# Two mixtures of experts in a four-layer block: products turned, the gate as a column, logits kept

## The edit

In `m1` the down-products are turned: the relu output is held and W2 is streamed, so the result is tokens by features. The gate is one column per expert, used with the addition into X in one VectorE operation per batch. The bias b2 comes from one product of the gates with b2's rows, and the last expert's result lies in two banks of PSUM. In `m2` VectorE copies the logits to memory (`CTT`), the maxima over groups are taken from there, and the exponentials of the output weights come behind the experts. The experts' down-products are turned too, two experts at a time on the two halves of the rows of a bank, 48 products, with the bias bd from a product with a selection matrix; the weighted sums stand behind all experts. The gain norm_g is applied to the tokens ahead of the slots. The second hidden half is made twice on VectorE, in f32 and in f16.

```diff
 # TensorE, m1
-                            mm(bank((4, 0)[(e - 1) % 2]), W2[:, e - 1, c, :], HID[:, c, :], start=(c == 0),
-                               stop=(c == 3)).then_inc(sem["m1_dn_ps"], 1)
+                            for h in range(2):
+                                k = (0, 3)[h] if e == E1 else (4, 0)[(e - 1) % 2]
+                                for b in (2 * h, 2 * h + 1):
+                                    last = mm(bank(k, N * b, N * b + N), HID[:, c, N * b:N * b + N], W2[:, e - 1, c, :],
...
+                                if h or (e, c) == (E1, 3):
+                                    last.then_inc(sem["m1_dn_ps"], 1)
...
-                                mm(bank(1 + k % 3), SEL[:, k:k + 1].to_broadcast([2 * E1, 128]), CWT[:, :], start=True,
-                                   stop=True).then_inc(sem["m1_cb_ps"], 1)
-                    if s == M1N - 2:
-                        after("acc", E1 - 1)
-                        flip(5, ACC).then_inc(sem["m1_y_ps"], 1)
+                                last = mm(bank(2, N * b, N * b + N), CWT[:, N * b:N * b + N], B2R, start=True, stop=True)
+                            last.then_inc(sem["m1_b2_ps"], 1)
 # VectorE, m1
-                        dve.scalar_tensor_tensor(dst, bank((4, 0)[e % 2]), vec("b2", e), CBC[:, e % 4, :],
-                                                 ALU.add, ALU.mult).then_inc(sem["m1_t"], 1)
+                            for b in range(NB):
+                                last = dve.scalar_tensor_tensor(x[:, b, :], bank((4, 0)[e % 2], N * b, N * b + N), GATES[:, b, e:e + 1],
+                                                                x[:, b, :], ALU.mult, ALU.add)
+                            last.then_inc(sem["m1_acc"], 1)
 # VectorE, m2
+                def kept(k):
+
+                    dve.tensor_copy(CTT[:, k, :, :], bank4(LOGITS[k % 4])).then_inc(sem["m2_lc"], 1)
...
+                def slots_low(k):
+
+                    after("sh", k + 1)
+                    dve.scalar_tensor_tensor(SLS[:, 2 * k:2 * k + 2, 1, :], bank(SLOTS[k % 2]).rearrange("p (a n) -> p a n", a=2),
+                                             vec("norm_b"), SLS[:, 2 * k:2 * k + 2, 0, :], ALU.add, ALU.subtract).then_inc(sem["m2_sl"], 1)
...
+                    times(HTS[e % 4][:, 1, 0, :], e, 1).then_inc(sem["m2_hid"], 1)
...
+                    if 7 <= e < 15:
+                        k = e - 7
+                        dve.tensor_tensor(CTT[:, k, :, :], bank4(2), CTT[:, k, :, :], ALU.add).then_inc(sem["m2_lm"], 1)
 # ScalarE, m2: exponentials, turned_even, slots_high ahead of the experts, then
+                for k in range(8):
+                    weights(k)
+                    if k == 1:
+                        slots_out(6)
+                    if k == 5:
+                        slots_out(7)
 # TensorE, m2
-                        for c in range(2):
-                            last = thrice(bank(6, 0, 256), WDS[:, f, :], F2, 128 * c, HTS[f % 2][:, c, :, :], c == 0, c == 1)
-                        last.then_inc(sem["m2_dn_ps"], 1)
+                    mm(dst, SEL2[:, k, :], BDX.unsqueeze(1).to_broadcast([2 * E2, NB, D]), start=True, stop=False)
+                    after("low", 4 * k + 4)
+                    for c in range(2):
+                        for w, h in ((0, 0), (0, 1), (1, 0)):
+                            for b in range(NB):
+                                for a in range(2):
+                                    e = 2 * k + a
+                                    last = mm(dst[SL2 * a:SL2 * a + SL2, D * b:D * b + D], HTS[e % 4][:, c, h, SL2 * b:SL2 * b + SL2],
+                                              WDS[:, e, F2 * w + D * c:F2 * w + D * c + D], start=False, stop=(c == 1 and w == 1 and b == NB - 1))
...
-                            mm(dst, SET[:, 128 * k:128 * k + 128], MHT[:, :, :], start=True, stop=False)
-                            mm(dst, ONB[:, :], NMT[0:2, 0:T], start=False, stop=True).then_inc(sem["m2_l_ps"], 1)
...
+                for k in range(8):
+                    after("ctt", k + 1)
+                    after("es", k + 1)
+                    after("one", k + 1)
+                    for b in range(NB):
+                        at = (D + 1) * (b % 2)
+                        last = mm(bank(2 + b // 2, at, at + D + 1), CTT[:, k, b, :], ES[:, k, b, :],
+                                  start=(k == 0 and b % 2 == 0), stop=(k == 7 and b % 2 == 1))
+                    last.then_inc(sem["m2_cm_ps"], 1)
```

More of the change, by code:

```diff
@@ L88 @@
 per("my", xn=NB)
[L89 to L93, removed]
+per("m1", xx=1, xn_ps=1, xht=2, xlo=1, sc_ps=1, top=19, e2=1, cw_ps=1, cwt=1, b2_ps=1, ring=4 * E1,
+    up_ps=4 * E1, dn_ps=4 * E1 + 1, acc=E1, done=NB)
+per("m2", xpt=1, mg=1, lt_ps=8, lc=8, mxs=7, ex=8, rz=8, ed=8, pd_ps=8, pd_even=4, pd_odd=4, sl_ps=8, sh=8, sl=8,
+    gu_ps=2 * E2, gelu=2 * E2, ht=2 * E2, high=E2, hid=E2, low=2 * E2, dn_ps=8, one=8, es=8,
+    turn_ps=2, less=3, nmt=1, l_ps=1, lm=8, ctt=8, cm_ps=8, done=1)
 per("m3", xx=1, xpt=3, xlo=1, ds_ps=1, top=7, up_ps=2 * E3,
@@ L153, in build @@
         sem = semaphores("", PER)
-        loaded = semaphores("loaded_", ("x", "ct", "early", "rows", "c", "keep", "mid", "tiny", "mask", "late", "select",
+        loaded = semaphores("loaded_", ("x", "ct", "early", "rows", "c", "keep", "mid", "tiny", "mask", "late", "select", "half",
                                         "w1", "w2", "bounce0", "bounce1"))
@@ L187, in build @@
         LAT = sb("LAT", [128, N_LATE])
[L188 to L192, removed]
+        ROW = sb("ROW", [128, BROADCAST * D + 2])
+        BC = ROW[:, 0:BROADCAST * D].rearrange("p (k d) -> p k d", d=D)
+        GATE = ROW[:, BROADCAST * D:BROADCAST * D + 1]
+        SCALE2 = ROW[:, BROADCAST * D + 1:BROADCAST * D + 2]
+        BQ0, BK0, BV0, BP0, BO2, BV3, BO3, NG2 = range(8)
         def early(name):
@@ L416, in _ @@
             rstd(a1, "a1", 0)
-            pool.wait_ge(loaded["rows"], 16)
+            pool.wait_ge(loaded["rows"], 32)
             pool.wait_ge(sem["a1_xn"], NB)
@@ L511, in m1, with after @@
                         pool.tensor_tensor(X[:, :, :], X[:, :, :], AN[:, :, :], ALU.add).then_inc(sem["m1_xx"], 1)
+                        own = (IDN[0:2 * E2, E2 * i:E2 * i + E2].unsqueeze(2).to_broadcast([2 * E2, E2, SL2]) for i in range(2))
+                        pool.tensor_tensor(SEL2.rearrange("p k (a n) -> p (k a) n", a=2), *own, ALU.add).then_inc(by("sel2"), 1)
             def m2():
                 v = turn("m2")
+                def after(name, k=1):
+                    pool.wait_ge(sem["m2_" + name], v("m2_" + name, k))
@@ L515, in m2 @@
                 rstd(v, "mn")
[L516 to L534, removed]
@@ new lines, in m2 @@
+                for e in range(E2):
+                    for j in range(2):
+                        after("hid" if j else "high", e + 1)
+                        dst = HTS[e % 4][:, j, :, :]
+                        pool.tensor_tensor(dst[:, 1, :], HT[e % 2][:, j, :], dst[:, 0, :], ALU.subtract).then_inc(sem["m2_low"], 1)
+                    if e % 2 == 1:
+                        k = e // 2
+                        after("gu_ps", min(4 * k + 6, 2 * E2))
+                        pool.memset(ES[:, k, :, D:D + 1], 1.0).then_inc(sem["m2_one"], 1)
@@ L734, in m1 @@
                             act.wait_ge(sem["m1_cw_ps"], v("m1_cw_ps", 1))
[L735 to L741, removed]
+                            copy(CWT, bank(3, 0, T, E1), "m1_cwt")
             def m2():
@@ L746, in after @@
                     act.wait_ge(sem["m2_" + name], v("m2_" + name, k))
[L747 to L760, removed]
+                act.wait_ge(sem["mn_xh_ps"], v("mn_xh_ps", 1))
@@ new lines, in m2, with exps @@
+                act.activation(MHT[:, :, :], bank4(0), ACT.Identity, bias=vec("norm_b"),
+                               scale=vec("norm_g")).then_inc(sem["m2_xpt"], 1)
+                def exps(k):
+                    after("lc", k + 1)
+                    if k >= 5:
+                        after("pd_ps", k - 4)
+                    for b in range(NB):
+                        last = act.activation(ED[k % 5][:, b, :], bank(LOGITS[k % 4], 128 * b, 128 * b + 128), ACT.Exp,
+                                              bias=NM2[:, k, b:b + 1], accum_out=ZZ2[:, k, b:b + 1])
+                    last.then_inc(sem["m2_ex"], 1)
@@ new lines, in turned_even, with slots_high @@
+                def turned_even(k):
+                    after("pd_ps", k + 1)
+                    if k >= 2:
+                        after("sl_ps", k - 1)
+                    copy(PD[0][:, :, :], bank4(TURNED), "m2_pd_even")
+                def slots_high(k):
+                    after("sl_ps", k + 1)
+                    act.activation(SLS[:, 2 * k:2 * k + 2, 0, :], bank(SLOTS[k % 2]).rearrange("p (a n) -> p a n", a=2),
+                                   ACT.Identity, bias=vec("norm_b")).then_inc(sem["m2_sh"], 1)
@@ new lines, in m2, with slots_out @@
```

(210 more changed lines are left out.)

276 lines of the change are left out of this document (89 added, 187 removed).

## The program it belongs to

```python
def _L1_ffn_ref(x, Wg, gamma, beta, W1, b1, W2, b2):      # E, K, D, F = 8, 2, 128, 512
    scores = xf @ Wg
    w, idx = jax.lax.top_k(scores, K)
    w = jax.nn.softmax(w, axis=-1)
    ...
    h = jax.nn.relu(jnp.einsum('end,edf->enf', normed, W1) + b1[:, None, :])
    out = jnp.einsum('enf,efd->end', h, W2) + b2[:, None, :] + xf[None, :, :]
    cw = jnp.sum(w[..., None] * jax.nn.one_hot(idx, E, dtype=w.dtype), axis=1)
    y = jnp.einsum('ne,end->nd', cw, out)

def _L2_ffn_ref(x, norm_g, norm_b, slot_g, slot_b, scale, slot_embeds, Wg, bg, Wu, bu, Wd, bd):
    # E, S, F = 16, 64, 256
    x = _layernorm(x, norm_g, norm_b)
    se = _layernorm(slot_embeds, slot_g, slot_b) * scale
    logits = jnp.einsum('bnd,esd->bnes', x, se)
    dispatch = jax.nn.softmax(logits, axis=1)
    combine = jax.nn.softmax(logits.reshape(x.shape[0], x.shape[1], -1), axis=-1)
    slots = jnp.einsum('bnd,bnes->besd', x, dispatch)
    gate = jax.nn.gelu(jnp.einsum('besd,edf->besf', slots, Wg) + bg[None, :, None, :], approximate=False)
    up = jnp.einsum('besd,edf->besf', slots, Wu) + bu[None, :, None, :]
    eout = jnp.einsum('besf,efo->beso', gate * up, Wd) + bd[None, :, None, :]
    return jnp.einsum('bns,bso->bno', combine, eout)
```

## Baseline

| what | value |
| --- | --- |
| median of 3 runs | 349.34 us (349.27 to 353.03) |
| span of the profiled execution, slowest core | 347.1 us |
| spans of the 8 cores | 342.8 to 347.1 us |
| TensorE products | 292.5 us, 84% of the span |
| VectorE | 209.7 us, 60% |
| ScalarE | 195.5 us, 56% |
| GpSimd | 127.7 us, 37% |

### Its profile

The page is one execution under the profiler, slowest core; times in us unless marked ns, Lnnn a source line. Parts: engine busy times, 40 slices in busy tenths (PEclk is TensorE's granted clock), DMA queues, the critical chain, the costliest instruction groups (busy, mean ns, idle before and its releaser), DMA issues.

```text
span 347.1 us, 5915 instructions; the slowest of 8 cores (342.8 to 347.1 us)
## 1 busy us (share of the span) xinstructions
PE 292.5 (84%) x2222; PEld 184.6 (53%) x2222; DVE 209.7 (60%) x515; ACT 195.5 (56%) x415; POOL 127.7 (37%) x133
## 2 busy tenths in 40 slices
PE   2978698779999996989877978699987779799993
PEld 2745255434343342536743754588974458555663
DVE  2497854474768766566547872333324574658996
ACT  2221232736969881466717968687871488245652
POOL 3406184071000001137423753454542058036563
PEclk9985689999999999999569999999999855589999
DMA  7991000051256640000000000000000000000000
GB/s 231 324 333 55 1 0 1 2 165 77 72 182 216 222 157 2 0 3 2 2 1 0 2 1 2 0 2 0 2 2 2 0 2 2 2 0 2 0 4 32
DMA packets 3364, 18.26 MB, mean 53 GB/s; under 512 B 639, under 2 KB 895, under 8 KB 1799
## 3 DMA queue, kind: packets, MB, share of 16 engines
q1 hardware_dynamic: 3191, 17.63, 15.2%
q10 hardware_dynamic: 144, 0.25, 0.2%
HBM read 17.61 MB, written 0.26 MB: 51 GB/s over the span
## 4 chain that ended last, share of the span: by engine, by line
PE 52%; DVE 20%; ACT 13%; issue 6%; POOL 4%; DMA 4%; SPq 0%; DVEq 0%; ACTq 0%; POOLq 0%
PE PS L1753 5%; PE PS L1376 3%; ACT MA L787 3%; DVE MA L1099 2%; DMA AA<-in_split 2%; PE PS L1882 2%; PE PS L1879 2%; PE PS L1878 2%; PE PS L1380 2%; POOL MA L470 2%; PE PS L1382 2%; PE PS L1381 2%; PE PS L1866 2%; PE PS L1643 2%; DMA EAR<-in_early 2%
## 5 line engine op out<-in xcount | busy, mean ns | idle before, releaser
L404 POOL TENSOR_TENSOR ARS<-AVE,EXPO 128x4 f32<-128x4 f32 x8 | 8.5, 1062 | 78.7 <-DVE AVE L872 78.7
L500 POOL TENSOR_TENSOR MA<-MA 120x1024 f16<-120x1024 f32 x12 | 26.2, 2188 | 28.1 <-ACT MA L691 28.0
L1753 PE MATMUL PS<-MA,W 128*128 128x512 f32 x64 | 32.3, 594 | 0.0
L1099 DVE TENSOR_REDUCE MA<-PS 128x4 f32<-128x480 f32 x32 | 19.5, 652 | 9.8 <-PE PS L1609 9.7
L714 ACT ACTIVATE MA<-PS,B1P 128x512 f32<-128x512 f32 x32 | 22.0, 686 | 5.4 <-PE PS L1747 3.3
L543 POOL TENSOR_TENSOR MA<-MA 128x512 f16<-128x512 f32 x16 | 18.5, 1159 | 16.5 <-ACT MA L829 16.5
L1376 PE MATMUL PS<-SELX 128*128 128x512 f16 x78 | 23.1, 436 | 1.3 <-ACT SET L641 1.3
L554 ACT ACTIVATE MA<-PS 128x512 f32<-128x512 f32 (+3 forms) x37 | 16.2, 456 | 13.8 <-PE PS L1592 7.4
L554 ACT ACTIVATE ANT<-PS 128x256 f32<-128x256 f32 (+2 forms) x15 | 6.4, 427 | 30.8 <-PE PS L1566 13.4
L685 ACT ACTIVATE MA<-PS 120x1024 f32<-120x1024 f32 x16 | 16.4, 1026 | 6.6 <-PE PS L1643 6.4
L1237 DVE SCALAR_TENSOR_TENSOR MA<-PS,BUS,MA 128x256 f32<-128x256 f32 x16 | 7.7, 484 | 18.4 <-ACT MA L764 18.4
(11 more groups left out here) (377 smaller groups left out, 929.1 us busy)
## 6 DMA issues: line engine op xcount, KB each, us to landing
AA<-in_split SPq DMA_DIRECT2D x9, 1024.0 KB, 5.0
W<-in_w SPq DMA_DIRECT2D x2, 2048.0 KB, 19.1
MA<-in_mid SPq DMA_DIRECT2D x1, 1216.0 KB, 9.6
SELX<-in_select SPq DMA_DIRECT2D x1, 512.0 KB, 17.1
ROW<-in_rows SPq DMA_DIRECT2D x1, 449.0 KB, 6.5
EAR<-in_early SPq DMA_DIRECT2D x1, 384.0 KB, 5.4
X<-in_x SPq DMA_DIRECT2D x1, 256.0 KB, 3.9
LAT<-in_late SPq DMA_DIRECT2D x1, 256.0 KB, 17.1
```

The lines of the kernel that those rows point to most:

```text
L500: pool.tensor_tensor(ETL[u % 3][0:S2], ET[u % 2][0:S2], ETH[u % 3][0:S2], ALU.subtract).then_inc(sem["at_etl"], 1)
L1099: dve.tensor_reduce(MX[:, b, NK * j:NK * j + NK], bank(n % 2 + (6 if (b, r) == (0, 1) else 0), 0, NK * S2).rearrange("p (h k) -> p h k", h ...
L1753: mm(bank((4, 0)[(e - 1) % 2]), W2[:, e - 1, c, :], HID[:, c, :], start=(c == 0), stop=(c == 3)).then_inc(sem["m1_dn_ps"], 1)
```

## Measured

The edit saved 1.3% of the run time.

The changed kernel took 346.18 us (median of 4 runs), the kernel before 351.1 us beside it; the ratio is 0.9872, 95% interval 0.9831 to 0.9914. The change makes the kernel faster by 1.3%, well short of the 3.2% that was forecast. The profiled execution spans 344.5 us where it was 347.1 us.

The account below looks back on a forecast made before the run. TensorE was taken to bound both mixtures in their steady stretches. From 349.3 us, 3.2 (first mixture), 4.7 (second mixture) and 3 us (halves at once, on average) were taken off: 338.4, stated as 338 us, range 329 to 344.

Parts of the forecast that it names:

- the first mixture: First mixture of the kernel: fewer gate broadcasts and a shorter tail, less an added bias product, to save 3.2 us.
- The second mixture: Second mixture: 4.7 us from kept logits and turned downs, plus 3 us on average if 64-column halves run at once.
- the eight broadcasts of the gate: First mixture: eight 512-column f16 products of 0.22 us each go, 1.8 us in all.
- the bias product: First mixture: the added product for the bias costs 0.9 us, set against the 1.8 us of broadcasts.
- the tail: End of the first mixture: 2.3 us go, since half of the last expert is added early.
- only two copies and three slot roundings remain: Second mixture, before the first gelu: with kept logits, little work remains, so it comes near 207 instead of 213.78 us.
- 1.5 us of filling for the experts: Second mixture, from the first gelu on: an estimated 1.5 us of filling beside TensorE's 42.4 us of work.
- The forecast's likelier case: Second mixture's experts: short products take 0.056 us each, a double down 2.7 us, 2.9 with its bias.
- the case that the two halves of TensorE run at once: Second mixture's experts: a double down takes half, up to 10 us more go; given a third, 3 us on average.
- The rival of the prediction: Second mixture's double downs: short products wait for weight loads, 21 us more, about 363 us; chance of slower 0.05.

## Looking back

### Why the prediction was wrong

The direction was right, the size was not: 338 us were forecast with a range from 329 to 344 us, and 346.18 us were measured. Of the 8.2 us between them, 1.8 us are the kernel before, which took 351.1 us beside it and not 349.3; the rest is the change. The measured gain of 1.3% comes from the first mixture alone, which became 3.53 us shorter. The second mixture, where 7.7 us were forecast, gave nothing, because a loop of waits between TensorE and VectorE ate what the kept logits saved.

**The first mixture: right.** The prediction took 3.2 us: the eight broadcasts of the gate gone, the bias product added, 2.3 us of the tail gone. Eight cores show 62.97 before and 59.44 us after. With this half of the change alone the kernel took 0.9872 of the time before, what the whole change took. The tail, from the last down-product to the power of the next normalisation, went from 4.56 to 2.26 us, the 2.3 us that were forecast. One term was too small: a broadcast filled 0.32 us in the first mixture's chain of waits before, not the 0.22 us that the forecast took from a later stage,

```profile
127.83 0.32 PE PS L1767
```

so eight of them are 2.6 and not 1.8 us.

**The step that failed: "only two copies and three slot roundings remain" before the first gelu.** The prediction counted the work left behind the last exponentials and took 6.8 us off; it did not lay the new orders of the engines beside each other. The part up to the first gelu went from 32.46 to 33.29 us instead. The change had taken logits, output weights and one rounding out of it, but it also reordered it. TensorE now makes the logits of group k+3 behind the turn of group k and the slots of group k-1; VectorE copies the turned exponentials of an odd group only behind the maxima of the group three further on. So TensorE's next turn waits for a copy, the copy stands behind maxima, and the maxima wait for logits that TensorE has yet to make: 2.1 to 2.4 us at every second group. With the copy moved ahead on VectorE and nothing else, the part took 29.03 us and the kernel 0.9755 of the time before; with the logits moved ahead on TensorE instead, 27.29 us and 0.9752. Either cut gives back about 4 us of the whole kernel, more than half of what the change fell short by. VectorE's load is not the cause, since neither cut takes any work away. The term was too large even so: without the loop the part is 3.4 to 5.2 us shorter than before, and not 6.8.

**A second step: 1.5 us of filling for the experts.** The forecast's likelier case gave a double down of two experts, 48 short products, 0.056 us a product; a third was given to the case that the two halves of TensorE run at once. That case came true: 48 products in 1.46 us, 0.030 us each. The eight double downs took 11.7 us and not 21.5, but the sum held only 3 us for it. That is luck in the total: the other steps were off by some 7 us more than it shows (an estimate from these two numbers). With double downs of this length and all its other terms, the forecast gives about 41 us from the first gelu to the sums. It took 49.8 us. About 6 us of the difference lie at the start: on the slowest core 10.1 us pass from the gelu's table load to the first double down, where the up-products of two experts need 2.6 and 1.5 us of filling were allowed. TensorE waits 2.5 us for the first hidden values and 1.2 us for VectorE's last maxima over groups (up to 1.8 us on other cores), and much of what it does between runs at half speed: the granted clock was 0.69 there, between the levels of 1.2 and 2.4 GHz, and a 256-column product took 0.21 us and not 0.11. Another 1.4 us lie in six steady pairs of experts at 4.50 and not 2 x 1.3 + 1.46 + 0.2 = 4.26 us, and 0.9 us is the wait ahead of the last double down. With unused products in TensorE's waits the clock stayed at full speed and this part took 47.97 us. With the odd copies ahead and the maxima turned one expert later it took 46.81 us.

**The clock: not foreseen.** The kernel before held 1.00 up to the first gelu and had 0.84 at the experts' start on seven of eight cores. In the changed kernel TensorE waits some 2 us at every second group; over the part up to the first gelu the granted clock was 0.90 to 0.95 on six cores, and 1.00 on the two others, behind waits of the same 2.1 to 2.5 us. At the experts' start it was 0.69 on six cores and 0.84 on two. "TensorE: Matmul & The Clock Gate" in the Trainium skill says, under What's actually happening, that activity releases a throttle and idling brings it back; this trace agrees on six of eight cores, and holding the clock with unused products was worth 2.4 us in the stage. The lower clock follows the waits, but not the loop alone. With the odd copies moved ahead and no unused products, six of eight cores ran the experts in 47.97 us, what they take at full clock. With the logits moved ahead instead, the clock was still 0.69 at the experts' start and they took 49.58 us. Why the two cuts differ there is open.

**The rival of the prediction**, that each short product waits for its weight load and the kernel takes 363 us, did not come up: a short product took 0.030 us.

### What to carry to other kernels

When a change rewrites several engines' programs, counting what work remains is not enough: write down, for one round of the steady loop, what each engine waits for and what stands ahead of it in its own program, and follow that around until it closes. A copy that frees a buffer for the engine that feeds everyone goes ahead of work that waits for that same engine. And look for short, regular waits on TensorE (2 us of every 6.7 here): they are paid once as waits and, on six of eight cores here, again in the clock.

### What was not expected of the hardware

- Two 64-column halves of TensorE, each with its own held weights and its own stream, writing the two halves of the rows of one bank: 48 products of 128 columns in 1.46 us, against 0.056 us for one of full width, 1.84 times as fast. "TensorEngine Tiling (Array Packing)" in the Trainium skill, under Theoretical Speedup, has up to 2x for a dimension of 64; the trace comes within a tenth of that.
- The same page, under Key Properties, says that changing the tiling mode drains the engine. In line with it, the first full-width product of 256 columns behind a double down took 0.21 to 0.22 us in the chain of waits, where the next ones took 0.11. No run here isolates it.
- The clock fell on TensorE on six of eight cores though no wait in the part up to the first gelu of the changed kernel was longer than some 2.5 us; on the two others it held 1.00 behind waits of the same length, and the part took 32.64 us, as with unused products in the waits.
